# A residual carried by the weights: the unit matrix on the diagonal in place of rows of x

### Which function is being tuned?

```python
# x: (32, 128, 2048) float32, ids: (32,) adapters; W: 2048 x 2048, A: 32 x 16 x 2048, B: 32 x 2048 x 16
result = einsum('bsd,od->bso', x, W) + bias
h      = einsum('bsd,brd->bsr', x, A[ids])
result = result + einsum('bsr,bor->bso', h, B[ids])
return x + result
```

### What does the change do?

The unit matrix `eye` is added on chip to the diagonal blocks of weight quadrants that hold the diagonal of W: the chunks of P1 when loaded (`w_diag`), the raw quadrants of the preparations (`prep_diag`), and the inner units of P3 that are loaded raw from the diagonal (`unit_diag`). x is no longer an input in rows; `add_out` is gone, read-out takes what was kept directly, and P5 writes one block `u4` that P7 and P3 both load.

```diff
-OUT_AT = {P2: ((6,), (5,)), P5: ((2, 3), (4, 5)), P4: ((2,), (4,)), P7: ((2,), (4,))}
+OUT_AT = {P2: ((6,), (5,)), P5: ((2,), (4,)), P7: ((2,), (4,))}
+DIAGONAL = ((0, 0), (1, 1))
...
             def load_out(tile):
                 ph, i, j = tile
-                if ph not in OUT_AT:
+                if ph != P7:
                     return
...
-                whats = {P2: [x[bass.ds(t, 1), :, 0:HALF]],
-                         P5: [x[bass.ds(TILES + t, 1), :, HALF:], x[bass.ds(t, 1), :, HALF:]],
-                         P4: [x[bass.ds(TILES + t, 1), :, 0:HALF]],
-                         P7: [u4[0, bass.ds(t, 1)]]}[ph]
...
+                sp.dma_start(pool[:, b], u4[bass.ds(row(tile), 1)]).then_inc(pool_in[b], DMA)
...
-                          P5: [u4[0, bass.ds(t, 1)], u4[1, bass.ds(t, 1)]],
+                          P5: [u4[bass.ds(t, 1)]],
...
             def w_high(ph, k):
                 s = slot(ph, k)
-                act.wait_ge(w_in[s], DMA * ((KC * ph + k) // SLOTS + 1))
+                if ph == P1:
+                    act.wait_ge(diag_added, k + 1)
+                else:
+                    act.wait_ge(w_in[s], DMA * ((KC * ph + k) // SLOTS + 1))
...
             def unit_high(u):
-                if 4 <= u < 10:
+                if INNER[u // 2][2] in DIAGONAL:
+                    act.wait_ge(diag_added, unit_diags(u))
+                elif 4 <= u < 10:
...
+            def add_eye(what, at):
+                rows = what[:, at:at + P]
+                nc.vector.tensor_tensor(rows, rows, eye[:].bitcast(f32), ALU.add).then_inc(diag_added, 1)
+
+            def w_diag(k):
+                dve.wait_ge(w_in[slot(P1, k)], DMA)
+                add_eye(w_raw[:, slot(P1, k)], k * P)
+
+            def prep_diag(n, b):
+                if n < KC:
+                    add_eye(pool[:, b], n * P)
+                    return
+                for c in range(2):
+                    add_eye(pool[:, b], c * BANK + (2 * (n - KC) + c) * P)
...
                 (a, b, c), loads, _ = prep_place(n)
                 dve.wait_ge(pool_in[a], DMA * (loads[0] + 1))
+                prep_diag(n, a)
+                dve.wait_ge(pool_in[c], DMA * (loads[2] + 1))
+                prep_diag(n, c)
                 dve.wait_ge(pool_in[b], DMA * (loads[1] + 1))
+                dve.wait_ge(diag_added, prep_diags(n, 2))
                 nc.vector.tensor_tensor(pool[:, a], pool[:, b], pool[:, a], ALU.subtract).then_inc(w_summed, 1)
-                dve.wait_ge(pool_in[c], DMA * (loads[2] + 1))
...
-            def add_out(tile):
-
-                ph, i, j = tile
-                kept = keep[:, bass.ds(row(tile) * HALF, HALF)]
-                dve.wait_ge(acc_read, TILES * (P1 if ph == P2 else P6) + row(tile) + 1)
-                for b in OUT_AT[ph][j]:
-                    dve.wait_ge(pool_in[b], DMA * (LOADS[ph][b] + i + 1))
-                    to = kept if ph == P4 else pool[:, b]
-                    did = nc.vector.tensor_tensor(to, pool[:, b], kept, ALU.add)
-                did.then_inc(out_added, 1)
...
                     if ph in (P2, P5, P7):
-                        for b in OUT_AT[ph][j]:
-                            rows = pool[:, b, first:first + n]
-                            did = nc.vector.tensor_tensor(rows, sums, rows, ALU.add)
+                        rows = pool[:, OUT_AT[ph][j][0], first:first + n]
+                        did = nc.vector.tensor_tensor(rows, sums, rows if ph == P7 else to, ALU.add)
...
                 if ph == P7 and row(tile) in UNIT_SPLIT:
+                    unit_diag(UNIT_SPLIT[row(tile)])
                     unit_low(UNIT_SPLIT[row(tile)])
...
+            def unit_diag(u):
+                if INNER[u // 2][2] not in DIAGONAL:
+                    return
+                dve.wait_ge(w_in[unit_slot(u)], DMA * (KC * P3 // SLOTS + 1))
+                for c in range(2):
+                    add_eye(unit_raw(u), c * BANK + (2 * (u % 2) + c) * P)
...
                         if p == 0 and 10 + o < UNITS:
                             unit_low(10 + o)
+                            if o == 1:
+                                unit_diag(12)
+                                unit_diag(13)
...
+            dve.wait_ge(eye_filled, 3)
+            w_diag(0)
             first_low_part(0, 0)
             a_low(Tile(P1, 0, 0))
             w_low(P1, 0)
+            w_diag(1)
             first_low_part(1, 0)
             a_low(Tile(P1, 0, 1))
             w_low(P1, 1)
             for g in range(1, 4):
+                w_diag(2 * g)
+                w_diag(2 * g + 1)
                 first_low_part(0, g)
```

More of the change, by code:

```diff
@@ L53 @@
 SUM_PHASES = (P6, P7)
-ADD_PHASES = (P2, P5, P4)
 S1, S2 = 0, 1
@@ L150, in loads_before @@
                 n[b] += times * len(INNER_PREP)
-        for at in (MORE_AT.get(q), OUT_AT.get(q)):
+        for at in (MORE_AT.get(q), OUT_AT[q] if q == P7 else None):
             if at:
@@ L224, in prep_place, with unit_diags, lora_kernel @@
             (stores[0] + 2 * m, stores[1] + m, stores[2] + m))
-def lora_kernel(nc, xT, x, wT, bias, aT, bT, ids, w_sums, q_sums, s_sums, u4, bias_rows, b_stacks, out):
+def unit_diags(u):
+    before = sum(INNER[v // 2][2] in DIAGONAL for v in range(u + 1))
+    return KC + 2 * KC + 4 * len(INNER_PREP) + 2 * before
+def lora_kernel(nc, xT, wT, bias, aT, bT, ids, w_sums, q_sums, s_sums, u4, bias_rows, b_stacks, out):
     f32, f32r = mybir.dt.float32, mybir.dt.float32r
@@ L296, in lora_kernel @@
         b_cleared = sem("b_cleared")
-        out_added = sem("out_added")
+        diag_added = sem("diag_added")
         h_paired = sem("h_paired")
@@ L520, in load_out @@
                 ph, i, j = tile
-                if ph not in OUT_AT:
+                if ph != P7:
                     return
[L523 to L532, removed]
-                whats = {P2: [x[bass.ds(t, 1), :, 0:HALF]],
-                         P5: [x[bass.ds(TILES + t, 1), :, HALF:], x[bass.ds(t, 1), :, HALF:]],
-                         P4: [x[bass.ds(TILES + t, 1), :, 0:HALF]],
-                         P7: [u4[0, bass.ds(t, 1)]]}[ph]
[L537 to L541, removed]
+                b = OUT_AT[ph][j][0]
+                sp.wait_ge(pool_out[b], DMA * (STORES[ph][b] + i))
+                sp.dma_start(pool[:, b], u4[bass.ds(row(tile), 1)]).then_inc(pool_in[b], DMA)
             def store(tile):
@@ L669, in load_u_block @@
                     sp.wait_ge(u_block_out[buffer_of(p, s)], DMA * (p // 2))
-                sp.dma_start(u_block(p, s), u4[1, pair_row(p, s)]).then_inc(u_block_in[buffer_of(p, s)], DMA)
+                sp.dma_start(u_block(p, s), u4[pair_row(p, s)]).then_inc(u_block_in[buffer_of(p, s)], DMA)
             def load_pair_b(p, s):
@@ L978, in x_low, with prep_diags @@
                 nc.vector.tensor_tensor(x_lo[:, j], x_raw(j), x_hi[:, j], ALU.subtract).then_inc(x_lo_done, 1)
+            def add_eye(what, at):
[10 more added lines that the diff above has]
+                    add_eye(pool[:, b], c * BANK + (2 * (n - KC) + c) * P)
+            def prep_diags(n, parts):
+                return KC + (2 * n + parts if n < KC else 2 * KC + 4 * (n - KC) + 2 * parts)
             def w_low(ph, k):
@@ L1067, in read_out @@
                 t = row(tile)
-                if ph in ADD_PHASES:
-                    add_out(tile)
                 dve.wait_ge(*whole_of(tile))
-                if ph in ADD_PHASES:
-                    dve.wait_ge(out_added, nth(tile, ADD_PHASES) + 1)
+                if ph in (P2, P5):
+                    b = OUT_AT[ph][j][0]
+                    if ph == P2 and i == 0 and j == 0:
+                        dve.wait_ge(piece_split, len(PIECE_IN[P1]))
+                    dve.wait_ge(acc_read, place(tile))
+                    if STORES[ph][b] + i:
+                        dve.wait_ge(pool_out[b], DMA * (STORES[ph][b] + i))
                 if ph == P7:
@@ L1528 @@
         "xT": laid(x.reshape(SEQS, ROWS, CHUNKS, P).transpose(0, 3, 2, 1)),
-        "x": laid(x),
         "wT": laid(w.reshape(2, HALF, CHUNKS, P).transpose(0, 2, 3, 1)),
@@ L1546 @@
     b_stacks = nc.dram_tensor("b_stacks", (ADAPTERS, 2, COLS_B, HALF), mybir.dt.float32, kind="Internal").ap()
-    u4 = nc.dram_tensor("u4", (2, TILES, P, HALF), mybir.dt.float32, kind="Internal").ap()
+    u4 = nc.dram_tensor("u4", (TILES, P, HALF), mybir.dt.float32, kind="Internal").ap()
     out = nc.dram_tensor("out", (SEQS, ROWS, D_OUT), mybir.dt.float32, kind="ExternalOutput").ap()
```

### Where does the old version spend its time?

How to read it: one execution, slowest core, us unless ns; L and a number is a source line. 1 busy time by engine, 2 the same in 40 slices (tenths; PEclk the granted TensorE clock), 3 DMA queues, 4 the chain that set the end, 5 groups by cost and what they waited for, 6 DMA issues and landing times.

```text
span 1306.3 us, 18426 instructions
## 1 busy us (share of the span) xinstructions
PE 1293.3 (99%) x7064; PEld 1191.7 (91%) x7064; DVE 709.3 (54%) x1011; ACT 251.4 (19%) x470; POOL 90.3 (7%) x68
## 2 busy tenths in 40 slices
PE   9999999999999999999999999999999999999998
PEld 9999998999997888899999999999988888878887
DVE  4444336445356444455556653455654544688886
ACT  4111212111221000121001221111212111322222
POOL 0000010000000000000000000001100000033323
PEclk9999999999999999999999999999999999999999
DMA  5576677887668776776667877577868877976661
GB/s 201 185 262 226 249 252 279 291 270 265 214 238 277 243 248 236 249 258 240 247 237 261 269 243 223 182 251 263 286 220 287 286 265 260 318 254 244 228 235 70
DMA packets 98480, 320.41 MB, mean 245 GB/s; under 512 B 10834, under 2 KB 20098, under 8 KB 98434
## 3 DMA queue, kind: packets, MB, share of 16 engines
q1 hardware_dynamic: 98434, 319.88, 71.5%
HBM read 219.16 MB, written 101.20 MB: 245 GB/s over the span
## 4 chain that ended last, share of the span: by engine, by line
PE 83%; DMA 6%; SPq 5%; DVE 3%; issue 1%; POOL 1%; ACT 1%; DVEq 0%; ACTq 0%
PE acc L1361 29%; PE acc L1373 23%; PE acc L1366 17%; DMA pool<-wT 4%; PE acc L1443 4%; PE acc L1445 3%; PE acc L1447 3%; PE acc L1407 2%; SPq L507 1%; DMA out<-keep 1%; SPq L418 1%; DMA w_raw<-wT 1%; SPq L437 1%; POOL pool L1289 1%; DMA w_raw<-w_sums 1%
## 5 line engine op out<-in xcount | busy, mean ns | idle before, releaser
L1373 PE MATMUL acc<-w_lo,x_hi 128*128 128x320 f32 (+2 forms) x2048 | 484.4, 338 | 2.4 <-DVE w_lo L983 2.4
L1373 PEld LDWEIGHTS acc<-w_lo,x_hi 128*128 128x128 f32 x2048 | 352.2, 189 | 25.3 <-DVE w_lo L983 3.2
L1361 PE MATMUL acc<-w_hi,x_hi 128*128 128x352 f32 x1536 | 335.3, 326 | 1.1 <-ACT w_hi L800 1.1
L1361 PE MATMUL acc<-w_hi,x_lo 128*128 128x352 f32 (+1 forms) x1536 | 329.5, 322 | 0.0
L1361 PEld LDWEIGHTS acc<-w_hi,x_lo 128*128 128x128 f32 x1536 | 262.7, 189 | 0.0
L1361 PEld LDWEIGHTS acc<-w_hi,x_hi 128*128 128x128 f32 x1536 | 259.4, 190 | 1.6 <-DVE w_hi L991 1.1
L795 ACT ACTIVATE x_hi<-pool 128x1024 fp32r<-128x1024 f32 x94 | 99.2, 1055 | 577.5 <-PE acc L1373 244.9
L1366 PE MATMUL acc<-w_hi,x_hi 128*128 128x512 f32 x512 | 161.0, 395 | 1.4 <-DVE x_lo L978 1.4
L1366 PE MATMUL acc<-w_hi,x_lo 128*128 128x512 f32 x512 | 159.7, 392 | 0.0
L978 DVE TENSOR_TENSOR x_lo<-pool,x_hi 128x1024 fp32r<-128x1024 f32 x94 | 116.4, 1238 | 51.2 <-ACT x_hi L795 51.2
L1366 PEld LDWEIGHTS acc<-w_hi,x_lo 128*128 128x128 f32 x512 | 96.1, 188 | 22.6
(11 more groups left out here) (81 smaller groups left out, 976.1 us busy)
## 6 DMA issues: line engine op xcount, KB each, us to landing
pool<-xT SPq DMA_DIRECT2D x138, 512.0 KB, 6.0
pool<-x SPq DMA_DIRECT2D x64, 512.0 KB, 5.8
pool<-wT SPq DMA_DIRECT2D x40, 512.0 KB, 7.5
out<-pool SPq DMA_DIRECT2D x36, 512.0 KB, 2.9
w_sums<-pool SPq DMA_DIRECT2D x32, 512.0 KB, 3.6
w_raw<-w_sums SPq DMA_DIRECT2D x32, 512.0 KB, 6.5
s_sums<-pool SPq DMA_DIRECT2D x32, 512.0 KB, 7.5
pool<-s_sums SPq DMA_DIRECT2D x32, 512.0 KB, 5.0
```

The source lines that it names most:

```text
L1361: mm = nc.tensor.matmul(acc[j][:, o, low:high], xs, w_hi[:, s, base + o * COLS_A + low:base + o * COLS_A + high], start=(k == 0 and part = ...
L1373: mm = nc.tensor.matmul(acc[j][:, o, low:low + n], x_hi[:, j, k], w_lo[:, slot(ph, k), first:first + n], start=False, stop=end and (ph not ...
```

### What were the times without the change?

| | before |
|---|---|
| median of 3 runs | 1306.15 us (1305.05 to 1307.66) |
| span of the profiled execution | 1306.3 us |
| TensorE busy | 1293.3 us (99%) |
| VectorE busy | 709.3 us (54%) |
| ScalarE busy | 251.4 us (19%) |
| GpSimd busy | 90.3 us (7%) |
| moved by DMA | 320.4 MB, 245 GB/s |
| mean granted TensorE clock | 0.997 |

### Faster or slower?

Change in run time: +0.33%.

The changed kernel takes 1310.35 us, a median of six runs (1307.93 to 1310.70), beside 1306.25 us for the kernel before on the same chip (1303.64 to 1307.66). The ratio is 1.0033, 95% interval 1.0022 to 1.0045: slower by about 4 us.

What follows compares the result with a forecast made beforehand. TensorE was taken to bound the kernel, so only seams count: 1306.15 - 1.2 + 0.3 + 0.3 + 0.6 = about 1306.1 us, no change. It predicted 1306.0 us, between 1303.0 and 1309.0.

Steps and rivals of the forecast that it cites:

- The bound: Whole kernel: TensorE busy 1293.3 of 1306.3 us, so removed loads, stores and VectorE passes are worth nothing outside the seams.
- the price of the preparations: Seam into P2, VectorE serial: a preparation there gets two additions more, partly absorbed by gaps, +0.3 us.
- The gain at the seam into P6: Seam into P6: TensorE waits 1.4 us for an x_lo; dropping VectorE's 1.22 us addition before it takes back 1.2 us.
- The start: Kernel start: one new addition comes between the first weight's landing and ScalarE's split, +0.3 us.
- The last seam: Last seam: four additions, about 1.0 us, on VectorE with 0.34 us to spare, before the 2.0 us x_lo wait: +0.6 us.
- The strongest way to the other side: Relief of VectorE and transfers closes P2's 2.4 us waits and half the last seam's 2.0 us: about 1302.5 us.

### Why was the prediction wrong?

**The bound was right.** TensorE is busy 99% of the span before and after, no matmul was added, and the removal of 42 MB of transfers and 89 us of VectorE work was worth nothing outside the seams between phases. That only the waits of TensorE count held, but for the stretches of lower granted clock that follow some of them.

**The step that failed is the price of the preparations.** A preparation makes differences of weight quadrants on chip and stores them for later phases. The prediction put the additions to them at +0.3 us, for "two additions more, partly absorbed by gaps", and only for the one preparation that stands at the seam into the second phase, P2. That seam cost 3.8 us: the lag, by which a matmul starts later than the same one in the kernel before, went from 0.40 to 4.18 us over it. Two things were missed. First, the diff does not only add two small passes. It also moves the wait for a third quadrant ahead of the first subtraction, which used to run while that quadrant landed. Secondly, a preparation is a link in a chain that spans all of P1: subtractions, their stores, a reload, GpSimd's subtraction, its store. SyncE issues all of these in one order with everything else and stands still at each wait (in the changed kernel from 169.5 to 179.0 us for GpSimd's subtraction in the fourth preparation). Slack took up almost all that the first two preparations lost, but the loss of the third and the fourth was handed on, and behind the fourth the x of the next phase's first tile was issued 5.03 us later. The later preparations, in P2, moved nothing: the lag stays the same from 250 us to the seam into P6.

**The main cause of the outcome is that moved wait.** Put alone into the kernel before, it costs 3.5 us by the ratio (1.0027, interval 1.0015 to 1.0038; the medians are 1309.5 and 1305.6 us) and makes a wait of 2.5 us at the start of P2. Taken back alone in the changed kernel, with all additions kept, the time is 1304.5 us (ratio 0.9990, interval 0.9979 to 1.0002, where the changed kernel has 1.0033), and the changed kernel's new wait of 3.7 us is gone. The two sizes, 0.27% and 0.43%, do not contradict each other, given the intervals. So without the moved wait the rest of the change is worth about nothing, as predicted (1.3 us faster by the ratio, with no change inside the interval). That the delay travels in SyncE's order of issue is shown by a run that issues the last store of a preparation behind the next load of x: with the moved wait still there, the wait at P2 is gone and the time is 1301.43 us, against 1307.42 us for the kernel before on the same chip (ratio 0.9953).

**The gain at the seam into P6 was right in mechanism and too small.** The prediction took back 1.2 us for the dropped addition of x; TensorE's 1.4 us wait there vanished, and the lag fell by 2.0 us. It did so in each of the five traces that have the change, and not where only the wait was moved.

**The start** was put at +0.3 us, and TensorE was 0.40 us late there. One pair of traces can't show that size: with the same additions at the start, three other runs were 0.59 us early, 0.72 us late and 1.13 us late, and the run that moved only the wait, whose start is that of the kernel before, was 0.93 us early. And in the changed kernel the start was not paid: without the additions at the start TensorE only waited longer at P2 (4.7 us and not 3.7 us), with a time of 1311.59 us, because x came when SyncE issued it.

**The last seam** was put at +0.6 us. In the changed kernel its wait grew from 2.0 to 2.7 us, which is that size. In four other runs with the same four additions it was 2.2, 2.3, 2.3 and 2.7 us, so the term lies between 0.2 and 0.7 us. In two of these four the granted clock stayed at 1.00 at that seam, and TensorE came out of it 1.3 and 0.9 us earlier against the kernel before: whether the clock falls there weighs more than the term.

**The range** ended at 1309 us. The strongest way to the other side was sought among faster outcomes, from work taken off; none was looked for in a wait that the diff moves. That faster way, the closing of the waits into P2 and of half of the last seam's, was also summed 0.2 us too low (2.4 and 1.0 us off 1306.1 us are 1302.7 us); it did not come, for the waits grew from 2.4 to 2.9 us and from 2.0 to 2.7 us. Between 2.2 us of lag in the traces and 4.1 us between the medians some 2 us are not placed. The profiled execution of the kernel before was probably one of its longer ones. Its span is 1306.3 us, and those of the 27 other executions of that kernel whose spans are on record are 1300.5 to 1306.2 us, some 1.8 us or more below their device times, so that its own time was likely about 1308 us, above the three runs timed before, and not among them. Its mean granted clock of 0.997 stands in only five of the 27, and in all six executions of the changed kernel. That the clock makes up the missing 2 us is argued, not shown.

### What carries over to other kernels?

Read a diff for the waits that it moves, not only for the work that it adds: a wait put ahead of work that used to overlap with a landing transfer takes that overlap away each time it runs. Where one engine issues all transfers in order, follow the chain of issues back from the first tile of the next phase. Delay can be handed on there unseen from round to round, as from the third preparation to the fourth here, and TensorE shows no wait until the slack is used up; where there is slack enough, as in the first two, the same delay costs nothing. A store that waits for a slow engine belongs behind the loads that the bottleneck needs next: here that order made the changed kernel faster than the kernel before.

### What was not expected of the hardware?

GpSimd and VectorE slowed each other where both subtracted at once. In the kernel before GpSimd's subtraction of 128x1024 took 2.41 us and an x_lo pass of VectorE that started 0.65 us after it took 2.84 us where others take 1.22 us. In the changed kernel the subtraction met a w_lo pass that had started 0.19 us before it, and it was GpSimd that took longer, 3.30 us (rows of both engines' timelines, before and then after):
```profile
171.68 2.41 POOL L1289 TENSOR_TENSOR pool<-pool 128x1024 f32<-128x1024 f32 x1 [35.62 <-DMA pool<-wT]
172.33 2.84 DVE L978 TENSOR_TENSOR x_lo<-pool,x_hi 128x1024 fp32r<-128x1024 f32 x1
```
```profile
175.48 1.23 DVE L998 TENSOR_TENSOR w_lo<-w_raw,w_hi 128x1024 fp32r<-128x1024 f32 x1 [0.34 <-ACT w_hi L794]
175.67 3.30 POOL L1314 TENSOR_TENSOR pool<-pool 128x1024 f32<-128x1024 f32 x1 [37.13 <-DMA pool<-wT]
```
These 0.9 us stand in the chain to the x of P2, which grew from 3.99 us late at GpSimd's start to 4.88 us at its store. The Trainium skill, in "SBUF — State Buffer", section "Who interferes with whom", says that a VectorE instruction with two SBUF inputs contends with a GpSimd instruction that reads SBUF, and that the order of issue decides which of the two is held up. Both traces agree: the one that started second took longer, 2.84 us for VectorE in the one order and 3.30 us for GpSimd in the other.

Behind the new wait TensorE's granted clock fell. The windows from 198 to 202 us (length; busy time and count of PE, PEld, DVE, ACT and POOL; then the granted clock, DMA share and GB/s) show 0.60 in the changed kernel, so a mix of 2.4 and 1.2 GHz, and 1.00 in the one with the late store:
```profile
198.00:202.00 4.00, 4.00 (x16) 4.00 (x17) 1.28 (x3) 0.00 (x0) 0.00 (x0) 0.60 1.02 389
```
```profile
198.00:202.00 4.00, 4.00 (x28) 4.00 (x27) 2.87 (x5) 0.33 (x1) 0.00 (x0) 1.00 1.00 338
```
TensorE looks fully busy in both, and starts 16 matmuls in the one and 28 in the other. The three matmuls at 197.93 us take 1.22 us where three take some 0.65 us at the full clock. The kernel before paid for such a stretch too, at 207 us behind its own 1.7 us wait, so here it moved rather than came on top:
```profile
207.00:211.00 4.00, 4.00 (x17) 4.00 (x16) 1.24 (x4) 0.36 (x2) 0.00 (x0) 0.57 0.72 247
```
